# A selective-scan kernel whose units of work are regrouped by channel group and whose last stages are cut up by direction and turned onto positions

### What is the reference?

```
def mamba_mixer(x, ...):                    # x: (4 * batch, 256, 64), I = 128 channels, N = 16 states
    hs, gate = split(x @ W_in.T)
    hs = silu(causal_depthwise_conv(hs) + conv_b)
    dt_r, Bm, Cm = split(hs @ W_x.T)
    dt = softplus(dt_r @ W_dt.T + b_dt)
    # for every position t, channel i, state n:
    state = exp(dt_t * A) * state + dt_t * B_t * u_t
    y_t   = sum_n state * C_t
    y = (ys + hs * Dp) * silu(gate)
    return y @ W_out.T

h   = x + mamba_mixer(rmsnorm(x, rms_w1))
out = rmsnorm(h, rms_wf)                    # per direction
o   = (out[0] + flip_w(out[1]) + flip_h(out[2]) + flip_hw(out[3])) / 4
return layernorm(o, ln_w, ln_b)             # over the 64 channels
```

### Which lines change?

- The eight units of a half run in the order (q, j) = 00, 01, 10, 11, 12, 13, 02, 03. Neighbours share a channel group, so dt * u is spread at s = 0, 2 and 6 (three times a half, not five). B rows of j = 1 are needed one unit earlier, C rows of j = 1 too, and the loads are reordered to match.
- GpSimd makes the inputs of s = 4 and 5 of each half (8 of 32, not 7), from a copy of ps_u that ScalarE takes after the decays of s = 3.
- The state ring has 8 buffers, not 6, and the sums of a pair of units are issued later in TensorE's program.
- The last two units have their columns ordered by direction: four half scans, four half products (three on GpSimd, one on VectorE) and sums by direction; the very last part goes through ps_u, a gate of its own (`gated_last`) and a projection of its own. The warm-up matmuls ahead of the last sum are gone.
- Image 0 takes its RMS norm in one piece of 512 columns. The last LayerNorm puts positions on partitions: `out_means` gives centred values with 128 positions down and 64 channels across, the variance is a reduction along the row, the inverse is 128x2 values, and two scalar_tensor_tensor operations apply it with weight and bias.
- Scratch tiles are shared to make room.

```diff
-X_RING, H_RING = 4, 6
-POOL_INPUTS = (6, 10, 14, 18, 22, 26, 30)
+X_RING, H_RING = 4, 8
+ORDER = ((0, 0), (0, 1), (1, 0), (1, 1), (1, 2), (1, 3), (0, 2), (0, 3))
+PAIR = (0, 1, 0, 1, 2, 3, 2, 3)
+POOL_INPUTS = tuple(RUN * k + s for k in range(2 * IMAGES) for s in (4, 5))
...
-        self.j = self.s // SPLIT
-        self.q = (self.s + self.j) % SPLIT
+        self.q, self.j = ORDER[self.s]
...
     def loads(self):
 
-        return self.s == 0 or self.s % 2 == 1
-
...
+        return self.s in (0, 2, 6)
...
             load_c(0, 0)
+            load_c(0, 1)
             load_b(0, 3)
-            load_c(0, 1)
             load_c(0, 2)
             load_c(0, 3)
             for k in range(1, 2 * IMAGES):
-                for j in range(STEPS):
-                    load_b(k, j)
-                    load_c(k, j)
+                for pair in range(2):
+                    for j in (2 * pair, 2 * pair + 1):
+                        load_b(k, j)
+                    for j in (2 * pair, 2 * pair + 1):
+                        load_c(k, j)
             for b in range(IMAGES):
                 store_out(b)
...
                 pe.wait_ge(step_done, k + 1)
                 if k == 0:
-                    pe.wait_ge(*((b_first_done, PER), (b_done, 1))[q])
+                    pe.wait_ge(b_first_done, PER * (q + 1))
...
-            def sum_states(n):
-
-                pe.wait_ge(products, min(n + SPLIT, UNITS - 1))
-                if n + SPLIT == UNITS:
-                    pe.wait_ge(last_product, 1)
+            def sum_states(first):
+
+                pair = (first, first + SPLIT)
+                pe.wait_ge(products, first + SPLIT + 1)
                 for m in range(PER):
-                    for i in range(SPLIT):
-                        u = Unit(n + i)
-                        last = mm(ps_y[ROWS * u.q:ROWS * (u.q + 1), :], w("ident2"), state[(n + i) % H_RING][:, m, :],
-                                  start=False, stop=(u.j == STEPS - 1 and m == PER - 1), tile_position=(0, ROWS * u.q))
+                    for n in pair:
+                        u = Unit(n)
+                        last = mm(ps_y[ROWS * u.q:ROWS * (u.q + 1), :], w("ident2"), state[n % H_RING][:, m, :],
+                                  start=False, stop=(u.s == RUN - 1 and m == PER - 1 or u.s == RUN - 3 and m == PER - 1),
+                                  tile_position=(0, ROWS * u.q))
                 last.then_inc(sums, 1)
...
+            def sum_late(n):
+
+                u = Unit(n)
+                pe.wait_ge(products, n + 1)
+                for m in range(PER):
+                    mm(ps_y[ROWS * u.q:ROWS * (u.q + 1), :], w("ident2"), state[n % H_RING][:, m, :],
+                       start=False, stop=(n == UNITS - 3 and m == PER - 1), tile_position=(0, ROWS * u.q))
+
+            def sum_part(n, d):
+
+                u = Unit(n)
+                last_one = n == UNITS - 1
+                if d == 1 and last_one:
+                    pe.wait_ge(last_part, 1)
+                else:
+                    pe.wait_ge(first_parts, 1 + 2 * d + last_one)
+                for m in range(PER):
+                    last = mm((ps_y, ps_u)[d][ROWS * u.q:ROWS * (u.q + 1), L * d:L * (d + 1)], w("ident2"),
+                              by_direction(flat(state[n % H_RING][:, :, :]))[:, m, d, :],
+                              start=(d == 1 and m == 0 and not last_one), stop=(last_one and m == PER - 1),
+                              tile_position=(0, ROWS * u.q))
+                if last_one:
+                    last.then_inc(sums, 1)
+
+            def hid(i):
+
+                b = (i + 1) // 2
+                if i == 0:
                     pe.wait_ge(step2_done, SPLIT * 2 * IMAGES)
                 else:
-                    pe.wait_ge(hnorm_done, 2 * b + h)
-                mm(w1[:, L * h:L * (h + 1)], ident, x2[b][:, :], start=True, stop=False)
-
-            def hid(b, h):
-
-                pe.wait_ge(yg_done, 2 * b + h + 1)
-                for rows in range(2):
-                    d = 2 * h + rows
-                    last = mm(w1[C * rows:C * (rows + 1), L * h:L * (h + 1)], w("w_out"), ordered(yg[b][:, d, :], d),
-                              start=False, stop=True)
-                last.then_inc(hid_mm, 1)
-
-            def hid_mean(b, h):
-
-                pe.wait_ge(hsq_done, 2 * b + h + 1)
+                    pe.wait_ge(hnorm_done, i)
+                for h in ((0, 1), (0,), (1,))[i]:
+                    mm(w1[:, L * h:L * (h + 1)], ident, x2[b][:, :], start=True, stop=False)
+                    pe.wait_ge(yg_done, 2 * b + h + 1)
+                    for rows in range(2):
+                        d = 2 * h + rows
+                        last = mm(w1[C * rows:C * (rows + 1), L * h:L * (h + 1)], w("w_out"), ordered(yg[b][:, d, :], d),
+                                  start=False, stop=(rows == 0 or i < 2))
+                if i < 2:
+                    last.then_inc(hid_mm, 1)
+
+            def hid_last():
+
+                pe.wait_ge(yg_last_done, 1)
+                mm(w1[C:, L:2 * L], packed[0:ROWS, START["w_out"]:START["w_out"] + C], ordered(yg_last[:, :], DIRS - 1),
+                   start=False, stop=True).then_inc(hid_mm, 1)
...
-            def out_means(b):
-
-                pe.wait_ge(hln_done, 2 * b + 2)
-                for h in range(2):
-                    pe.wait_ge(hnorm_done, 2 * b + h + 1)
-                    last = mm(w0[:, 0:L], w_mean[:, :], hnorm[:, h, :], start=(h == 0), stop=(h == 1))
-                last.then_inc(ocen_mm, 1)
-
-            def out_square(b):
-
-                pe.wait_ge(osq_done, b + 1)
-                pe.wait_ge(ocen_done, b + 1)
-                mm(w0[:, L:2 * L], mean_w[:, :], osq[:, :], start=True, stop=True).then_inc(oms_done, 1)
-
-            def out_final(b):
-
-                pe.wait_ge(oinv_done, b + 1)
-                pe.wait_ge(onorm_done, b + 1)
...
+            def out_means(b, weights, bank, counted):
+
+                pe.wait_ge(hln_done, 2 * b + 1)
+                pe.wait_ge(hnorm_done, 2 * b + 1)
                 for k in range(CHUNKS):
-                    last = mm(w0[:, L + C * k:L + C * (k + 1)], onorm[:, 128 * k:128 * (k + 1)], w_fin[:, :],
-                              start=True, stop=True)
-                last.then_inc(ofin_mm, 1)
+                    for h in range(2):
+                        last = mm(bank[:, C * k:C * (k + 1)], hnorm[:, L * h + 128 * k:L * h + 128 * (k + 1)], weights[:, :],
+                                  start=(h == 0), stop=(h == 1))
+                last.then_inc(counted, 1)
+
...
             spread_du(0)
+            b_first(2)
+            b_first(3)
             spread_step(0, 1)
-            b_first(2)
-            spread_du(1)
-            b_first(3)
...
+                if n % RUN == 1 and n > 1:
+                    sum_states(n - 5)
+                if n % RUN == 3 and n > 3:
+                    sum_states(n - 6)
+                if n % RUN == 5:
+                    sum_states(n - 5)
+                if n % RUN == 7:
+                    sum_states(n - 6)
...
+                    hid_mean(0)
+                if n == 26:
+                    out_scaled(0)
+                    out_centred(0)
                 if n == 28:
-                    hid_start(1, 0)
-                    hid(1, 0)
...
-            pe.wait_ge(scans, UNITS - 1)
-            warm(8)
-            sum_states(UNITS - 2)
-            hid_start(1, 1)
...
+                    hid_mean(1)
+
+            sum_late(UNITS - 4)
+            sum_late(UNITS - 3)
+            for d in range(2):
+                sum_part(UNITS - 2, d)
+                sum_part(UNITS - 1, d)
+            hid(2)
+            hid_last()
             warm(4)
-            hid_mean(1, 1)
+            hid_mean(2)
             warm(3)
-            out_means(1)
-            warm(2)
-            out_square(1)
-            warm(2)
-            out_final(1)
+            out_centred(1)
+            out_scaled(1)
...
-                    act.wait_ge(step_spread, n + 1)
+                    act.wait_ge(step_spread, 1)
                     act.wait_ge(dec_zeroed, n + 1)
-                    taken = (w0, w1)[n][:, :]
+                    taken = w0[:, :]
...
-                    last = f(later(ps_dec[n % 2][:, HALF * m:HALF * (m + 1)]), later(taken), ACT.Exp,
+                    into = later(ps_dec[n % 2][:, HALF * m:HALF * (m + 1)])
+                    if n >= UNITS - 2:
+                        into = by_direction(ps_dec[n % 2][:, :])[:, m, :, 1:]
+                    last = f(into, later(taken), ACT.Exp,
...
             def out_squares(b):
 
                 act.wait_ge(ocen_mm, b + 1)
-                at_least(act, oms_done, b)
-                f(osq[:, :], w0[:, 0:L], ACT.Square).then_inc(osq_done, 1)
-                at_least(act, onorm_done, b)
-                f(ocen[:, :], w0[0:C, 0:L], ACT.Copy).then_inc(ocen_done, 1)
+                at_least(act, ovar_done, b)
```

(155 more changed lines are left out.)

265 lines of the change are left out of this document (122 added, 143 removed).

### What did one profiled run look like?

The page is one execution under the profiler, slowest core; times in us unless marked ns, Lnnn a source line. Parts: engine busy times, 40 slices in busy tenths (PEclk is TensorE's granted clock), DMA queues, the critical chain, the costliest instruction groups (busy, mean ns, idle before and its releaser), DMA issues.

```text
span 153.9 us, 1509 instructions; the slowest of 8 cores (149.1 to 153.9 us)
## 1 busy us (share of the span) xinstructions
PE 122.1 (79%) x410; PEld 52.4 (34%) x410; DVE 124.7 (81%) x133; ACT 84.8 (55%) x164; POOL 94.8 (62%) x55
## 2 busy tenths in 40 slices
PE   7987989939994999659986577876884889659971
PEld 7874634304331233122331112312221332216751
DVE  2170787999999999999977999999599999995111
ACT  3178797892789166954272964365445633810241
POOL 7000000004979996999996099999938999991000
PEclk9999999995999999996999999998799599999999
DMA  2910003689992999988999499993000000000000
GB/s 57 182 80 0 0 0 137 85 134 250 236 257 39 197 282 291 364 189 216 235 260 307 99 191 249 280 262 88 2 0 0 2 0 21 0 0 0 0 0 17
DMA packets 6616, 19.27 MB, mean 125 GB/s; under 512 B 1232, under 2 KB 1616, under 8 KB 6608
## 3 DMA queue, kind: packets, MB, share of 16 engines
q1 hardware_dynamic: 5456, 17.09, 45.3%
q10 hardware_dynamic: 1152, 2.10, 3.8%
HBM read 16.95 MB, written 2.23 MB: 125 GB/s over the span
## 4 chain that ended last, share of the span: by engine, by line
POOL 27%; PE 27%; issue 20%; ACT 12%; DMA 7%; DVE 4%; ACTq 1%; POOLq 0%; DVEq 0%
POOL state L1030 24%; PE ps_y L538 6%; PE ps_dec L395 6%; DMA c_rep<-c_stage 6%; POOL x_in L1038 3%; ACT ps_dec L858 2%; PE ps_w L502 2%; PE ps_w L481 2%; DVE state L1228 1%; PE ps_u L517 1%; DMA c_stage<-c_rows 1%; PE ps_y L528 1%; DVE x_in L1217 1%; ACT L921 1%; ACT c_rows L818 1%
## 5 line engine op out<-in xcount | busy, mean ns | idle before, releaser
L1030 POOL TENSOR_TENSOR state<-state,c_rep 128x1024 f32<-128x1024 f32 x31 | 72.2, 2363 | 33.6 <-DMA c_rep<-c_stage 33.3
L1228 DVE TENSOR_TENSOR_SCAN state<-ps_dec,x_in 128x1024 f32<-128x1024 f32 x32 | 72.4, 2275 | 0.9 <-ACT ps_dec L858 0.8
L858 ACT ACTIVATE ps_dec<-step,a_neg 128x510 f32<-128x510 f32 x60 | 38.7, 678 | 21.9 <-DVE state L1228 20.5
L538 PE MATMUL ps_y<-state,packed 128*64 128x512 f32 x128 | 33.8, 652 | 7.9 <-POOL state L1030 7.9
L1217 DVE TENSOR_TENSOR x_in<-ps_u,b_rep 128x1024 f32<-128x1024 f32 x25 | 30.0, 1203 | 3.6 <-PE ps_u L517 3.6
L517 PE MATMUL ps_u<-whole,packed 128*128 128x512 f32 x40 | 22.5, 646 | 8.8 <-DVE x_in L1217 8.8
L1038 POOL TENSOR_TENSOR x_in<-du,b_rep 128x1024 f32<-128x1024 f32 x7 | 16.5, 2356 | 10.2 <-ACT du L843 10.2
L538 PEld LDWEIGHTS ps_y<-state,packed 128*64 128x64 f32 x128 | 8.2, 144 | 29.9 <-POOL state L1030 15.4
L395 PE MATMUL ps_dec<-warm_zero 128*128 128x128 f32 x84 | 14.0, 316 | 1.1 <-DVE warm_zero L1076 1.1
L517 PEld LDWEIGHTS ps_u<-whole,packed 128*128 128x128 f32 x40 | 6.8, 196 | 21.9 <-issue 19.4
L395 PEld LDWEIGHTS ps_dec<-warm_zero 128*128 128x128 f32 x84 | 13.1, 227 | 3.1 <-DVE warm_zero L1076 1.1
(11 more groups left out here) (161 smaller groups left out, 134.1 us busy)
## 6 DMA issues: line engine op xcount, KB each, us to landing
c_rep<-c_stage SPq DMA_DIRECT2D x16, 512.0 KB, 11.7
b_rep<-b_stage SPq DMA_DIRECT2D x14, 512.0 KB, 10.1
b_stage<-b_rows ACTq DMA_DIRECT2D x4, 256.0 KB, 7.6
c_stage<-c_rows ACTq DMA_DIRECT2D x4, 256.0 KB, 5.9
packed<-in_packed SPq DMA_DIRECT2D x1, 875.0 KB, 6.9
packed<-in_packed SPq DMA_DIRECT2D x1, 129.0 KB, 3.0
xa<-in_x_t SPq DMA_DIRECT2D x2, 64.0 KB, 2.5
out<-ofin SPq DMA_DIRECT2D x2, 64.0 KB, 1.7
```

Source lines behind the costliest of these rows:

```text
L538: last = mm(ps_y[ROWS * u.q:ROWS * (u.q + 1), :], w("ident2"), state[(n + i) % H_RING][:, m, :], start=False, stop=(u.j == STEPS - 1 and m ...
L858: last = f(later(ps_dec[n % 2][:, HALF * m:HALF * (m + 1)]), later(taken), ACT.Exp, scale=a_neg[:, at:at + 1])
L1030: tt(held, held, c_rep[u.k % 2][:, PER * u.j:PER * (u.j + 1), :], ALU.mult).then_inc(products, 1)
L1228: v.tensor_tensor_scan(state[n % H_RING][:, :, :].rearrange("p m t -> p (m t)"), ps_dec[n % 2][:, :], x_in[n % X_RING][:, :, :].rearrange( ...
```

### How long did it take before?

| | us |
|---|---|
| three runs: median (lowest, highest) | 155.35 (154.01, 155.51) |
| profiled execution, its own time | 155.74 |
| its span, slowest core | 153.9 |
| VectorE busy in the span | 124.7 |
| TensorE busy | 122.1 |
| GpSimd busy | 94.8 |
| ScalarE busy | 84.8 |
| first scan starts | 27.73 |
| last scan starts, ends | 136.2, 138.5 |

### What was predicted before the run?

VectorE was taken to bound the kernel from first scan to last, with the tail chain alone after. 155.35 - 1.7 (loop) - 4.1 (tail) = 149.5, plus 0.5 for colder TensorE and handoffs: 150.0 us, range 147.5 to 152.8.

### What happened to the run time?

The kernel now needs 3.4% more time.

The kernel after took 160.29 us (median of four runs, 159.50 to 160.71) against 154.83 us of the kernel before next to it (154.01 to 155.51): a ratio of 1.034, 95% interval 1.025 to 1.043. It is 5.5 us slower, where 150.0 us was forecast. The profiled execution took 160.11 us with a span of 158.3 us on its slowest core; before these were 155.74 and 153.9.

The account below looks back on a forecast made before the run.

Parts of the forecast that it names:

- the price of the first half: First half of the loop: new waits for GpSimd's inputs and the softplus maximum, overlapping, taken as 2.5 us.
- the two waits it named: First half: unit 5's input ready near 48.7 us (scan before at 46.87), softplus maximum waiting for ScalarE about there; 2.5 us together.
- sums now ask for older products: Loop: sums ask for products two units older; with three spreads a half, about 3 of 3.6 us of waiting goes.
- The gain of fewer spreads: Loop: three spreads a half, with sums of older products, take away about 3 of 3.6 us of waiting.
- the later halves: Loop after the first half: GpSimd keeps up and ends about with the scans; no cost given.
- the loop, forecast 1.7 us shorter: Loop: 1.2 us for one VectorE input less, plus 3 of waiting, minus 2.5 of new waits: 1.7 us less.
- The named way to a slower kernel: GpSimd's inputs hold VectorE about 2 us each half, GpSimd lags 2 us in the tail: near 156.5 us; slower 0.04.
- The tail: After the last scan: 2.5 us from its start, 2.0 from the norm, less 0.4 for small matmuls: 4.1 us less.
- The LayerNorm on positions: Tail, squares to end of last copy: 3.9 us before, 1.9 expected, so 2.0 less.
- the small matmuls of the means: Tail: eight small matmuls that now make the means cost 0.4 us.
- The start of the tail: Tail, product start to end of output projection: 5.7 us before, 3.2 expected, so 2.5 less.
- Three terms: Start of the tail: GpSimd ends about with the scans, a half product takes 0.9 us, the sum is short.

Follow-up runs that it names:

- three edits: Kernel after with VectorE making first-half inputs 4 and 5, first sum behind unit 8's spread, dt*u one unit earlier, fourth-half maximum one unit later: 156.17 us against 154.05.

### Why was the prediction wrong?

**The main cause.** The kernel got slower mostly since GpSimd, in the first half of the work, was given two inputs ahead of its first products and of its product dt * u for the next half. The dt * u product ended at 54.06 us instead of 50.88, and product 2 (the state of unit 2 times its C rows) at 50.5 instead of 43.9. TensorE's program has its first sum, which needs product 2, ahead of the spread of dt * u, so TensorE stood idle for 6.0 us, then summed at half the clock (3.68 us, not 1.94), and spread dt * u 4.4 us later than before. VectorE, which bounds the loop, waited 3.15 us for it. In all the first half (eight units, from the first scan to the next half's) took 34.3 us by the median of the eight cores, against 30.0 before: 4.3 of the 7.3 us by which the median span grew. Putting the first sum behind the spread and the product dt * u one unit ahead brought the kernel from 5.5 to 2.6 us over the kernel before; letting VectorE make the two inputs, from 5.5 to 3.1 us, although VectorE got 2.4 us more to do; and in the unchanged old kernel, making GpSimd's first product 7.2 us late by 5.5 us of foreign work and the wait ahead of it cost 8.4 us.

**The step that failed: the price of the first half.** The prediction took 2.5 us of new waits there, for GpSimd's two inputs and for the maximum of softplus, which had moved one unit ahead. It followed GpSimd's delay to the scan that reads its input (forecast 48.7 us, measured 48.22), and the two waits it named came to 1.94 and 0.83 us, 2.8 together. It did not follow the delay to the dt * u product and to the products that stand behind those inputs in GpSimd's program, from there to the sum that waits for them on TensorE, and to what stands behind that sum. That branch held VectorE for another 3.15 us. Its argument that sums now ask for older products holds by place in the program (product 2 where it was product 3) and did not help, as product 2 ended 0.9 us after the old product 3.

**The two forecast waits do overlap.** With the maximum one unit later VectorE's wait for the logarithm was gone and the next scan waited 2.87 us for GpSimd instead of 0.83, and the kernel was not faster (6.3 us over the kernel before, interval 1.033 to 1.050, against 5.5).

**The gain of fewer spreads was forecast from one core.** The prediction wanted back 3 of the 3.6 us that VectorE waits for dt * u in ps_u. That figure is the slowest core's. Five of the eight cores of before waited 1.4 to 1.6 us, of which 0.6 stand before the first scan, so they had only 0.8 to 1.0 us to give. In the kernel after the slowest core waits 4.8 us, 3.15 of it the wait above. With the first half mended by three edits that core waits 0.6 us, all before the first scan. The second half became 1.7 us shorter by the cores' median (28.8 to 27.1), but 1.5 us of VectorE's work for the fourth half's softplus moved out of it into the third, so hardly any gain of the spreads shows there.

**What the prediction put at nothing: the later halves.** It had no term for them but GpSimd keeping up. By the cores' median the third half took 3.5 us more and the fourth 2.3. In the trace of the slowest core the third half holds the moved work, a wait of 1.38 us for the softplus logarithm, 0.75 us for a spread and 0.37 us at the gate (VectorE's product of sums and gate, which now waits for a sum issued later), less 0.8 us for two norms that left it. The fourth holds 1.29 us at the gate and about 1 us more of image 0's norms. These are readings of the trace. Taking the wait for the logarithm away did not shorten the third half (29.3 us again), as the gate then waited 2.55 us. So the loop, forecast 1.7 us shorter, became 8.4 us longer by the median, 5.8 on the slowest core.

**The named way to a slower kernel.** The prediction saw GpSimd's two inputs hold VectorE for 2 us in each half and GpSimd lag 2 us in the tail, near 156.5 us. The engine was the right one and the lag in the tail came (2.5 us), but after the first half no scan waited for a GpSimd input; the loop lost its time by the ways above, and the kernel took 160.29 us.

**The tail: 4.1 us forecast, 1.1 came.** The tail is what follows the last scan. The LayerNorm on positions was sized right: from its squares to its end it takes 1.67 us (154.53 to 156.20), against 3.9 before, where 1.9 was forecast, and the small matmuls of the means cost 0.5 us against 0.4. The start of the tail was mis-sized: from the last scan's end to the end of the output projection it took 6.3 us, where 3.2 was forecast and 5.7 was measured before. The timeline after:

```profile
142.39 4.16 POOL L1087 TENSOR_TENSOR state<-state,c_rep 128x512 f32<-128x512 f32 x3
...
144.06 1.37 DVE L1308 TENSOR_TENSOR state<-state,c_rep 128x512 f32<-128x512 f32 x1
...
146.61 1.94 PE L590 MATMUL ps_u<-state,packed 128*64 128x256 f32 x8 [0.59 <-POOL state L1087]
...
148.59 0.42 DVE L1325 TENSOR_TENSOR yg_last<-ps_u,gate 64x256 f32<-64x256 f32 x1 [1.84 <-PE ps_u L590]
149.11 0.65 PE L609 MATMUL ps_w<-yg,packed 128*64 128x256 f32 x4
149.69 0.64 PE L617 MATMUL ps_w<-yg_last,packed 64*64 64x256 f32 x2
...
154.53 0.28 ACT L939 ACTIVATE osq<-ps_w 128x128 f32<-128x128 f32 x1 [1.72 <-PE ps_w L636]
...
155.73 0.47 DVE L1347 SCALAR_TENSOR_TENSOR ofin<-ps_y,oinv,packed 128x64 f32<-128x64 f32 x2 [0.60 <-ACT oinv L950]
```

Three terms were too small. GpSimd ended its last part at 146.55 us, 2.5 us after the last scan, where the prediction had it end about with the scans: it had waited until 126.2 us for the copy of ps_u with product 25 behind that wait in its program, and started that product 4.2 us after its scan. VectorE's half product took 1.37 us, not 0.9. And the last two part sums took 1.94 us where a short sum was taken. These were read from the trace and not tried by themselves. The same execution has two cores on which GpSimd had nearly caught up: there the tail took 10.5 us and not 12.2, but VectorE had waited 2.6 us and not 1.3 at the last gate in the loop, so that both stretches from unit 24 on came to 37.1 us against 37.5. A tail without the lag would have given 2.9 us of the 4.1.

**What the clock did.** From 36 to 60 us the slowest core's TensorE was granted 0.96 of full speed before and 0.78 after, and from 52 to 56 us, right after the 6 us of idle, 0.52, which is the level of 1.2 GHz and not 2.4. Keeping it busy with dummy matmuls through the idle 6 us restored the sum to 1.94 us and shortened the first half by 1.3 us, but the kernel stayed 4.8 us over the kernel before: in this stretch the clock made the main cause dearer and is not the cause. In other stretches it was not tried; the third half of the kernel after has a sum of 3.49 us, at 100.44 us, behind which a gate waited. That idle time lets the clock down is also what the Trainium skill says, "TensorE: Matmul & The Clock Gate", in its section on the clock gate; the trace agrees, with 5.99 us of idle ahead of a sum of 3.68 us.

**What stays open.** About 2.1 us over the kernel before remain with the first half mended. By the cores' median the loop is then still 4.2 us longer than before, in its third and fourth halves, and the tail 1.1 shorter. The trace shows the gate's waits and the moved norms there; their shares were not separated by a run.

### What carries over to other kernels?

An engine with long idle times is free only up to its first instruction that somebody waits for: put new work behind that one, or ask for every engine downstream what stands behind the instruction that will now wait. Follow a delay along all its readers, not only the nearest, and look at the program order of each engine in which it ends. One blocking wait ahead of the instruction that feeds the bottleneck can cost more than a reordering saves; then moving two instructions can be worth as much as moving work (2.9 and 2.4 us here). And before a wait is booked as a gain, look whether the other cores have it too: here 3.6 us on the slowest core were 1.4 to 1.6 on five of the eight.

### What did the runs show of the hardware?

- Sums of two units into different halves of the PSUM partitions cost as much as the sum of one. Taken in turn, eight records of 512 columns take 1.94 us; four records of one unit into one half, without a partner, take 1.93 us:

```profile
138.05 1.94 PE L568 MATMUL ps_y<-state,packed 128*64 128x512 f32 x8
...
140.19 1.93 PE L578 MATMUL ps_y<-state,packed 128*64 128x512 f32 x4 [0.21 <-POOL state L1070]
```

  The last two units share a channel group and so had no partner; that is why their eight records of 256 columns took 1.94 us. "TensorEngine Tiling (Array Packing)" of the Trainium skill says, under its key properties, that different tiles can run their matmuls in parallel; the two rows agree.
- GpSimd's third half product and VectorE's half product, both of two SBUF tiles, overlap in time in the tail, and one of them or both take longer. On the slowest core GpSimd's took 1725 ns, where its first two took 1271 and 1272, the first beside VectorE's scans and the second, already running, also beside the first 0.9 us of VectorE's product; VectorE's took 1370. On four other cores the two were alike (1710 to 1740 and 1367 to 1393 ns). On the remaining three GpSimd's kept its 1272 to 1279 ns, and VectorE's took 1315, 1333 and on one core 2625 ns. So which engine pays changes with the order in which they meet. The Trainium skill, "GPSIMD Engine Reference", key points, names contention with VectorE instructions of two SBUF inputs; these numbers agree, but the two operations were not run apart here.
